# Order of the first loads, positions prepared by quarters, one projection quarter moved ahead of the second unit, and the copies of transposed norm tiles given to two engines

**Profile.** One profiled execution on the slowest core, in us unless ns is written; L12 is line 12 of the kernel. 1 busy time (PEld: TensorE's weight loads), 2 busy tenths in 40 slices (PEclk: granted clock), 3 DMA queues, 4 the chain that ended last, 5 costly groups with the idle time before them and its releaser, 6 DMA issues.

```text
span 3653.0 us, 43694 instructions
## 1 busy us (share of the span) xinstructions
PE 3536.3 (97%) x16188; PEld 2285.3 (63%) x16216; DVE 2048.3 (56%) x3467; ACT 1099.5 (30%) x2011; POOL 1112.2 (30%) x1144
## 2 busy tenths in 40 slices
PE   7999999999999999989999799999999999999997
PEld 5665677667667667656666566565666655555554
DVE  6784444444444444455666877643443355788865
ACT  2443322222222232211111144333332234444420
POOL 4455343444444344412222355310100011112211
PEclk9999999999999999999999899999999999999998
DMA  4001000000000000100000100010010000111101
GB/s 184 30 1 41 1 30 1 30 1 29 26 4 30 1 30 1 35 16 12 23 12 28 36 13 1 1 51 12 22 33 1 1 12 24 35 35 46 35 18 46
DMA packets 83598, 90.05 MB, mean 25 GB/s; under 512 B 28321, under 2 KB 59425, under 8 KB 82753
## 3 DMA queue, kind: packets, MB, share of 16 engines
q1 hardware_dynamic: 83392, 87.28, 7.8%
HBM read 83.07 MB, written 4.19 MB: 24 GB/s over the span
## 4 chain that ended last, share of the span: by engine, by line
PE 90%; DVE 6%; issue 2%; ACT 1%; POOL 1%; DMA 0%; SPq 0%; DVEq 0%; POOLq 0%; another core or an unknown queue 0%; ACTq 0%
PE pp L1662 43%; PE ou L1816 11%; PE ou L1662 6%; PE sc L1662 5%; PE ou L1897 5%; PE ou L1928 5%; PE sc L1743 3%; PE tr L1761 3%; PE ou L1778 2%; PE ou L1795 1%; PE sc L1750 1%; PE sc L1732 1%; DVE small L1459 1%; PE sc L1861 1%; PE tr L1830 1%
## 5 line engine op out<-in xcount | busy, mean ns | idle before, releaser
L1662 PE MATMUL pp<-HT,W 128*128 128x512 f32 (+2 forms) x3904 | 1327.8, 493 | 23.8 <-DMA HT<-x_T 13.9
L1662 PEld LDWEIGHTS pp<-HT,W 128*128 128x128 f32 (+1 forms) x3904 | 632.1, 190 | 590.2 <-issue 581.7
L994 POOL TENSOR_TENSOR E<-E,small 128x512 f32<-128x512 f32 x256 | 264.1, 1052 | 1129.1 <-DVE small L1355 1129.1
L966 POOL TENSOR_TENSOR SW<-SW,AUX 128x512 f32<-128x512 f32 x160 | 203.6, 1273 | 382.2 <-ACT SW L1104 382.1
L1103 ACT ACTIVATE SW<-pp 64x512 f32<-64x512 f32 x160 | 95.2, 595 | 656.8 <-PE pp L1662 656.8
L1662 PE MATMUL ou<-W,OT 128*128 128x512 f32 x640 | 285.4, 593 | 0.9 <-ACT OT L1248 0.6
L1109 ACT ACTIVATE E<-E 128x512 f32<-128x512 f32 x256 | 160.2, 629 | 404.1 <-DVE E L1461 402.8
L1662 PEld LDWEIGHTS pp<-W,HT 128*128 128x128 f32 x2304 | 267.4, 192 | 17.0 <-issue 15.8
L1662 PE MATMUL pp<-W,HT 128*128 128x128 f32 (+1 forms) x2304 | 269.8, 275 | 0.0
L1404 DVE TENSOR_TENSOR QT<-pp,AUX 128x512 f32<-128x512 f32 x128 | 88.2, 690 | 304.8 <-ACT SW L1104 304.8
L1459 DVE TENSOR_REDUCE small<-sc 128x8 f32<-128x512 f32 (+1 forms) x256 | 175.9, 687 | 85.1 <-PE sc L1732 46.0
(11 more groups left out here) (176 smaller groups left out, 5162.6 us busy)
## 6 DMA issues: line engine op xcount, KB each, us to landing
W<-cross_q SPq DMA_DIRECT2D x8, 1024.0 KB, 5.5
W<-cross_o SPq DMA_DIRECT2D x8, 1024.0 KB, 8.3
HT<-x_T SPq DMA_DIRECT2D x4, 1024.0 KB, 11.6
X<-x_tok SPq DMA_DIRECT2D x4, 1024.0 KB, 15.9
HT<-ctx_T SPq DMA_DIRECT2D x4, 1024.0 KB, 16.0
HT<-ctx_T SPq DMA_DIRECT2D x16, 256.0 KB, 4.7
out<-X SPq DMA_DIRECT2D x4, 1024.0 KB, 4.3
W<-w1T SPq DMA_DIRECT2D x7, 512.0 KB, 3.9
```

The lines of the kernel that those rows point to most:

```text
L966: pool.tensor_tensor(sw3, sw3, sinv, ALU.mult).then_inc(s_swsin, 1)
L994: pool.tensor_tensor(e3, e3, rinv[:, n % 4, 0:blocks].unsqueeze(2).to_broadcast([P, blocks, 512 // blocks]), ALU.mult).then_inc(s_prob, 1)
L1662: ins = pe.matmul(ps, lhsT, rhs, start=i == 0, stop=i == len(pairs) - 1)
```

**Timings so far.**

| | before |
|---|---|
| time, median of 3 runs | 3654.64 us (3654.03 to 3654.65) |
| the profiled execution's own time | 3654.93 us |
| its span in the profile | 3653.0 us |
| TensorE busy (PE) | 3536.3 us, 97% |
| VectorE (DVE) | 2048.3 us, 56% |
| ScalarE (ACT) | 1099.5 us, 30% |
| GpSimd (POOL) | 1112.2 us, 30% |
| chain that ended last, by engine | PE 90%, DVE 6%, issue 2%, ACT 1%, POOL 1% |

**Computes.**

```python
def _L0_xattn_ref(query, key, value, position_ids, src_mask, Wq, Wk, Wv, Wo):
    ...
    cos_t, sin_t = _rope_tables(MAX_POS, D, ROPE_THETA)
    cos = cos_t[position_ids][:, None]
    sin = sin_t[position_ids][:, None]
    q = q * cos + _rotate_half(q) * sin
    k = k * cos + _rotate_half(k) * sin
    ...
x = _layernorm(x + _L0_attn_ref(x, L0_attn_Wq, L0_attn_Wk, L0_attn_Wv, L0_attn_Wo), axis=-1)
x = _layernorm(x + _L0_xattn_ref(x, ctx_4096, ctx_4096, pos_BxS2, mask_BxSxS2_ik0, L0_xattn_Wq, L0_xattn_Wk, L0_xattn_Wv, L0_xattn_Wo), axis=-1)
x = _layernorm(x + _L0_ffn_ref(x, L0_ffn_c1_w, L0_ffn_c2_w, L0_ffn_w1, L0_ffn_w2t), axis=-1)
x = _layernorm(x + _L1_attn_ref(x, L1_attn_Wq, L1_attn_Wk, L1_attn_Wv, L1_attn_Wo), axis=-1)
x = _layernorm(x + _L1_xattn_ref(x, ctx_4096, L1_xattn_Wq, L1_xattn_Wk, L1_xattn_Wv, L1_xattn_Wo), axis=-1)
x = _layernorm(x + _L1_ffn_ref(x, L1_ffn_gate_q, L1_ffn_gate_absmax, L1_ffn_up_q, L1_ffn_up_absmax, L1_ffn_down_q, L1_ffn_down_absmax), axis=-1)
```

**Patch.** Four things are changed together. The first loads come in another order: 128 columns of x, the query weights in four pieces, the key and value weights and the small rotary table, then the rest of the first group of x, the constants and last the positions; the first quarter's projection waits for its own 128 columns alone, and TensorE no longer waits for the constants ahead of everything but ahead of the first scores. The three VectorE operations on the positions, formerly two times over 1024 positions at the start, are made in each POS step for its 512. The third projection quarter (index 2) goes between the scores of the first and the second unit, where it formerly came after the transposes of the first. Of the four copies in an LNT step, ScalarE keeps tiles 0 and 2 and VectorE takes 1 and 3; the readers wait for the last two. The rotary table of the positions and the first output weights still come between the first and the second group of x.

```diff
--- before.py
+++ after.py
@@ -271,7 +271,7 @@
             ln = self.pending.pop(0)
             if not ln.final:
                 s = self.add("LNT", group=ln.group, n=ln.n, stage=ln.stage)
-                s.tr = self.use("tr", ("act",), TILES)
+                s.tr = self.alternate("tr", TILES)
                 self.turned[ln.n] = s
 
     def need(self, task):
@@ -288,13 +288,16 @@
         self.scores(units[0])
         if normed:
             self.after(normed)
+        if units[0].task.stage == 0:
+            self.quarter(*quarters[2])
+            quarters[2] = None
         for k, u in enumerate(units):
             if k + 1 < len(units):
                 self.scores(units[k + 1])
             else:
                 before_last()
             self.turn(u)
-            if k % 2 == 0 and k // 2 + 2 < len(quarters):
+            if k % 2 == 0 and k // 2 + 2 < len(quarters) and quarters[k // 2 + 2]:
                 self.quarter(*quarters[k // 2 + 2])
             if k % 2 and k >= 3:
                 v = units[k - 3]
@@ -581,8 +584,10 @@
         amask = KR[:, 512:1536].bitcast(U16)
         mask_raw = PT[:, :, :].rearrange("p a n -> p (a n)").bitcast(I32)
         cosT, sinT = AUX[:, 0:TOK], AUX[:, TOK:2 * TOK]
+        SUMf = SUM[:, :, :, :].rearrange("p a b n -> p (a b n)")
         posi = W[:, 5120:5120 + 2048].bitcast(I32)
         posf = W[:, 5120:5120 + 2048]
+        wrap = SUMf[:, 0:GT]
         onehot = W[:, 7168:8192].rearrange("p (r n) -> p r n", r=2)
         ptab = W[:, 8192:8192 + 512].rearrange("p (k n) -> p k n", k=4)
         iota = W[:, 9216:9220]
@@ -590,7 +595,6 @@
         paired = HT[:, :, :].rearrange("p c (b e s) -> p c b e s", e=2, s=SEQ)
         OTf = OT[:, :, :].rearrange("p a n -> p (a n)")
         PTf = PT[:, :, :].rearrange("p a n -> p (a n)")
-        SUMf = SUM[:, :, :, :].rearrange("p a b n -> p (a b n)")
         Ef = E[:, :, :].rearrange("p a n -> p (a n)")
         SWf = SW[:, :, :].rearrange("p a n -> p (a n)")
         VBf = VB[:, :, :].rearrange("p a n -> p (a n)")
@@ -685,6 +689,7 @@
         s_ptab = sem("rope_table_loaded")
         s_x = sem("x_loaded")
         s_ht = [sem(f"xT_{g}_loaded") for g in range(GROUPS)]
+        s_x0 = sem("first_quarter_of_xT_loaded")
         s_ctx = sem("ctxT_loaded")
         s_paired = [sem(f"paired_context_{g}_loaded") for g in range(GROUPS)]
         s_w = [sem("weights_even_loaded"), sem("weights_odd_loaded")]
@@ -751,7 +756,7 @@
         n_sets = sum(s for _, k, s in STAGES if k != "ffn1")
         for w in range(n_sets):
             _, kind, _ = set_kind(w)
-            dma_count[w % 2] += 16 * (2 if kind == "ffn0" else 4 if w else 3)
+            dma_count[w % 2] += 16 * (2 if kind == "ffn0" else 4 if w else 6)
             loaded[w] = dma_count[w % 2]
 
         stage3 = [t for t in cross_tasks if t.stage == 3]
@@ -769,6 +774,14 @@
                     eng.wait_ge(by_act[ring], u.act)
                 if u.dve is not None:
                     eng.wait_ge(by_dve[ring], u.dve)
+
+        def turned_tile(st, i, u):
+
+            b = st.group * GB + 2 * i
+            if st.stage < 3:
+                return (HT[:, :, TOK + b * SEQ:TOK + (b + 2) * SEQ],
+                        bank("tr", u)[:, :].rearrange("p (c n) -> p c n", c=KC))
+            return paired[:, :, b:b + 2, 1, :], bank("tr", u)[:, :].rearrange("p (c b s) -> p c b s", c=KC, b=2)
 
         def before(task):
             return cross_tasks[task.n - 1]
@@ -792,10 +805,19 @@
 
         @block.sync
         def _(sp):
-            sp.dma_start(posi, pos.to_broadcast([P, TOK])).then_inc(s_pos, 16)
+            sp.dma_start(HT[:, :, TOK:TOK + P], x_T[:, 0:P].rearrange("(c p) n -> p c n", p=P)).then_inc(s_x0, 16)
+            for c in range(KC):
+                sp.dma_start(W[:, c * 512:(c + 1) * 512], hd_w[0][0][c * P:(c + 1) * P, :]).then_inc(s_w[0], 16)
+            sp.dma_start(W[:, 2048:2560].rearrange("p (c n) -> p c n", c=KC),
+                         hd_w[0][1].rearrange("(c p) n -> p c n", p=P)).then_inc(s_w[0], 16)
+            sp.dma_start(W[:, 2560:3072].rearrange("p (c n) -> p c n", c=KC),
+                         hd_w[0][2].rearrange("(c p) n -> p c n", p=P)).then_inc(s_w[0], 16)
+            sp.dma_start(rope16[:, :, :], consts["rope16"]).then_inc(s_const, 16)
+            sp.dma_start(HT[:, :, TOK + P:TOK + GT],
+                         x_T[:, P:GT].rearrange("(c p) n -> p c n", p=P)).then_inc(s_ht[0], 16)
             for dst, name in ((ident[:, :], "ident"), (causal[:, :], "causal"), (own_head, "own_head"), (iota, "iota")):
                 sp.dma_start(dst, consts[name]).then_inc(s_const, 16)
-            sp.dma_start(rope16[:, :, :], consts["rope16"]).then_inc(s_const, 16)
+            sp.dma_start(posi, pos.to_broadcast([P, TOK])).then_inc(s_pos, 16)
 
             def load_set(w):
                 stage, kind, sub = set_kind(w)
@@ -819,8 +841,7 @@
                 sp.dma_start(q, dq_[:, sub * width:(sub + 1) * width].rearrange("(c p) n -> p c n", p=P)).then_inc(s, 16)
                 sp.dma_start(k, dk[:, sub * head:(sub + 1) * head].rearrange("(c p) n -> p c n", p=P)).then_inc(s, 16)
                 sp.dma_start(v, dv[:, sub * head:(sub + 1) * head].rearrange("(c p) n -> p c n", p=P)).then_inc(s, 16)
-                if w:
-                    sp.dma_start(o, do[sub * width:(sub + 1) * width, :].rearrange("(j p) n -> p j n", p=P)).then_inc(s, 16)
+                sp.dma_start(o, do[sub * width:(sub + 1) * width, :].rearrange("(j p) n -> p j n", p=P)).then_inc(s, 16)
 
 
             def load_codes(m):
@@ -861,13 +882,13 @@
                     sp.dma_start(paired[:, c, group * GB:(group + 1) * GB, 0, :],
                                  src.rearrange("p (b s) -> p b s", s=SEQ)).then_inc(s_paired[group], 16)
 
-            load_set(0)
             for g in range(GROUPS):
-                if g == 1:
+                if g == 0:
                     sp.dma_start(ptab, consts["ptab"].rearrange("(k p) n -> p k n", p=P)).then_inc(s_ptab, 16)
 
                     sp.dma_start(weights(HD16, 0)[3],
                                  hd_w[0][3].rearrange("(j p) n -> p j n", p=P)).then_inc(s_first_o, 16)
+                    continue
                 sp.dma_start(HT[:, :, TOK + g * GT:TOK + (g + 1) * GT],
                              x_T[:, g * GT:(g + 1) * GT].rearrange("(c p) n -> p c n", p=P)).then_inc(s_ht[g], 16)
             for t in range(GROUPS):
@@ -1247,15 +1268,9 @@
                             src = src[:, :, 0:3, :]
                         act.activation(dst, src, ACT.Copy).then_inc(by_act["ou"], 1)
                 if st.kind == "LNT":
-                    for i, u in enumerate(st.tr):
+                    for i, u in list(enumerate(st.tr))[::2]:
                         act.wait_ge(full["tr"], u.n + 1)
-                        b = st.group * GB + 2 * i
-                        if st.stage < 3:
-                            dst = HT[:, :, TOK + b * SEQ:TOK + (b + 2) * SEQ]
-                            src = bank("tr", u)[:, :].rearrange("p (c n) -> p c n", c=KC)
-                        else:
-                            dst = paired[:, :, b:b + 2, 1, :]
-                            src = bank("tr", u)[:, :].rearrange("p (c b s) -> p c b s", c=KC, b=2)
+                        dst, src = turned_tile(st, i, u)
                         act.activation(dst, src, ACT.Copy).then_inc(by_act["tr"], 1)
                 if st.kind == "F1":
                     task = st.task
@@ -1292,13 +1307,6 @@
                 dve.wait_ge(s, n)
 
 
-            dve.wait_ge(s_pos, 16)
-            wrap = onehot.rearrange("p r n -> p (r n)")
-            for i in range(2):
-                part = slice(i * 1024, (i + 1) * 1024)
-                then_wait(dve.tensor_scalar(wrap, posi[:, part], 0.0, float(POSITIONS), ALU.is_lt, ALU.mult), s_posf, 3 * i + 1)
-                then_wait(dve.tensor_tensor(posf[:, part], posi[:, part], wrap, ALU.add), s_posf, 3 * i + 2)
-                then_wait(dve.tensor_scalar(posf[:, part], posf[:, part], 0.0, POSITIONS - 1.0, ALU.max, ALU.min), s_posf, 3 * i + 3)
             dve.wait_ge(s_const, 5 * 16)
             dve.wait_ge(s_init, 3 + PAIRS)
             dve.tensor_copy(causal_b[:, :], causal[:, :]).then_inc(s_cb, 1)
@@ -1357,6 +1365,11 @@
             late_tail = None
             for st in steps:
                 if st.kind == "POS":
+                    dve.wait_ge(s_pos, 16)
+                    at, part = 3 * st.group, slice(st.group * GT, (st.group + 1) * GT)
+                    then_wait(dve.tensor_scalar(wrap, posi[:, part], 0.0, float(POSITIONS), ALU.is_lt, ALU.mult), s_posf, at + 1)
+                    then_wait(dve.tensor_tensor(posf[:, part], posi[:, part], wrap, ALU.add), s_posf, at + 2)
+                    then_wait(dve.tensor_scalar(posf[:, part], posf[:, part], 0.0, POSITIONS - 1.0, ALU.max, ALU.min), s_posf, at + 3)
                     for k in range(4):
                         n = 4 * st.group + k
```

(20 more changed lines are left out.)

**Predicted.** The prediction took TensorE, busy for 97% of the span, as the bound, with gains only where it stands still. Terms of -6, -2, +5 and -2 us summed to -5 us, giving 3649.6 us, range 3639 to 3660.

**Outcome.** New time over old: 1.0134, so slower.

The changed kernel takes 3704.38 us (median of 4 runs, 3702.77 to 3705.3) where the kernel before takes 3654.64 us: a ratio of 1.0134, with a 95% interval of 1.0118 to 1.0150. It is slower by about 50 us; the profiled execution took 3703.79 us, its span is 3702.0 us. The prediction was 3649.6 us, in a range of 3639 to 3660.

The account below looks back on a forecast made before the run.

Parts of the forecast that it names:

- a gain of 2 us over the 20 norm steps: Norm copies: two engines in turn halve a wait where VectorE is free, longer last-tile waits elsewhere; -2 us for 20 steps.
- the strongest way to the other side: Norm steps: VectorE reaches its copies behind a neighbouring norm's statistics; 0.6 us lost per step, 3664 us; slower had chance 0.11.
- half of the durations: POS steps: preparing positions adds some 1.3 us ahead of each one-hot matrix, straight onto the path; +5 us.
- -6 us for the loads: Kernel start: TensorE's 13.9 us wait for x shrinks to about 8, as the first quarter needs 1.84 MB; -6 us.
- -2 us for the quarter: Between the first two units: a projection quarter fills TensorE's wait of up to 3.1 us, part comes back; -2 us.

**Why the prediction was wrong.**

**The main cause is the copies of the norm tiles by VectorE.** The prediction gave the two engines in turn a gain of 2 us over the 20 norm steps. Given to the kernel before alone, they cost 45 us (3698.43 for 3653.25 us, the kernel before as measured beside it); taken out of the changed kernel, they give back 43 us, and the rest of the change costs about 4. A norm step has two PSUM banks for four tiles, so the fourth transpose needs the copy of the second tile, and that copy is now an instruction in VectorE's queue, behind whatever stands there. The worst step in the timeline of the changed kernel, TensorE's part (start and length in us, the instruction, and in brackets the idle time before it with what ended it):

```profile
1595.66 1.09 PE L1851 MATMUL tr<-ident,X 128*128 128x128 f32 x8
1597.36 0.66 PE L1851 MATMUL tr<-ident,X 128*128 128x128 f32 x4 [0.61 <-ACT HT L1274]
1604.69 1.12 PE L1851 MATMUL tr<-ident,X 128*128 128x128 f32 x4 [6.68 <-DVE HT L1561]
1605.74 1.89 PE L1682 MATMUL pp<-HT,E 128*16 128x512 f32 x2
```

VectorE's part of the same timeline:

```profile
1598.78 0.69 DVE L1497 TENSOR_TENSOR SUM<-OT,SUM 128x512 f32<-128x512 f32 x1
1599.38 1.89 DVE L1577 TENSOR_TENSOR X<-X,VR 128x512 f32<-128x512 f32 x3
1601.31 2.47 DVE L1586 BATCH_NORM_STATS2 small<-X 128x6 f32<-128x512 f32 x4
1603.69 0.37 DVE L1589 BATCH_NORM_AGGREGATE small<-small 128x2 f32<-128x6 f32 x4
1603.97 0.67 DVE L1561 COPY HT<-tr 128x512 f32<-128x512 f32 x1
```

The transposes of the first two tiles end at 1596.75 us. VectorE copies the second one at 1603.97, right behind the sums and the statistics of the next norm, without a pause in between; TensorE stands for 6.68 us. In the kernel before ScalarE made this copy, and the four tiles took TensorE 2.8 us where they now take 10.1:

```profile
1586.09 1.09 PE L1830 MATMUL tr<-ident,X 128*128 128x128 f32 x8
1587.79 1.15 PE L1830 MATMUL tr<-ident,X 128*128 128x128 f32 x8 [0.61 <-ACT HT L1259]
```

That it is the place in the queue and not the copy was tested on the seven steps where such work stands directly ahead: with the copies moved ahead of it in VectorE's order, and nothing else changed, TensorE's wait for them falls from 28.1 to 7.7 us and the kernel from 3704 to 3685 us. Some 28 us over the kernel with ScalarE's copies remain, about 9 of them in the norm steps and 6 in a new wait of TensorE for sums that the moved copies now delay; the rest of these 28 us was not taken apart. The Trainium skill (PSUM — Partial Sum Buffer, Engine vs sequencer instructions) says of the queues of ScalarE, VectorE and GpSimd that they "are strict FIFO"; the trace agrees, with 7 us between the tile and its copy.

The step of the prediction that failed is this term, -2 us for all 20 steps: it set waits halved where VectorE is free against longer waits where VectorE is behind other work, and gave the second too little. As the strongest way to the other side the prediction named the mechanism that came, VectorE reaching its copies behind the statistics of a neighbouring norm, but at 0.6 us a step, 3664 us in all. In the trace the 20 steps together grow by 32 us, 1.6 us a step, and nearly three quarters of that falls on seven of them. Both prices were one average for 20 steps that differ. In the kernel before VectorE works for 7.2 us without a pause, from 1587.28 to 1594.50 us, on the sums and statistics that now stand ahead of the copy shown above, so its size could have been read there. The 56% for which VectorE is busy over the span do not tell of such a place: from 1597 to 1605 us of the changed kernel it is busy for 7.57 of 8 us.

**The rest of those 43 to 45 us, some 11 to 13 us, lies outside the norm steps, and TensorE's clock is at least a part of it.** During the wait of 6.68 us the granted clock falls to 0.50, the lower of its two levels, 1.2 instead of 2.4 GHz, and it stays there for 3.5 us of the work behind the wait. The window of the changed kernel (from and to, length, busy PE, PEld, DVE, ACT and POOL, granted clock, DMA share, GB/s):

```profile
1601.40:1608.20 6.80, 3.51 (x7) 1.15 (x8) 3.93 (x10) 0.00 (x0) 1.25 (x2) 0.50 0.00 0
```

Over the whole trace the granted clock is at 0.50 for 113 us in the changed kernel and for 76 us with ScalarE's copies back, for 99 us with the copies in turn alone and for 68 us in the kernel before. These are 30 to 37 us more by the copies. The POS products below lose 1.7 us in a stretch of 3.4 us at 0.50; at that rate 30 to 37 us cost at most 15 to 19 us, an estimate from these rows, and less where TensorE stands still in them. Between the end of the seventh and the start of the eighth norm step, with a stretch at 0.50 from 1649.1 to 1655.9 us, TensorE falls back by another 2.4 us. No run changed the clock alone.

**The positions cost 12.5 us, not 5.** The prediction put half of the durations that the three operations had at the start, 1.3 us, into each of the four POS steps and took the rest as it was. Alone in the kernel before, this part costs 12.5 us (3665.79 for 3653.25, 8 to 17 us by the interval): in its trace TensorE's waits for the one-hot matrix grow by 8.7 us and the products behind them by 4.0 us. Two things were missed. The operations took 2.2 to 2.8 us and not 1.3: at the start GpSimd had finished its last instruction at 2 us, and in the POS steps it multiplies at the same time. The first POS step in the timeline of the changed kernel, VectorE's part:

```profile
41.17 0.70 DVE L1370 TENSOR_SCALAR SUM<-W 128x512 f32<-128x512 int32 x1
41.91 1.41 DVE L1371 TENSOR_TENSOR W<-W,SUM 128x512 f32<-128x512 int32 x1
43.36 0.72 DVE L1372 TENSOR_SCALAR W<-W 128x512 f32<-128x512 f32 x1
```

GpSimd's part:

```profile
40.55 2.23 POOL L1015 TENSOR_TENSOR E<-E,small 128x512 f32<-128x512 f32 x2 [2.53 <-DVE small L1363]
42.74 1.06 POOL L974 TENSOR_TENSOR KR<-KR,small 128x256 f32<-128x256 f32 x1
```

The last operation takes 0.72 us beside GpSimd here; in the second step, where GpSimd's last product has ended half a microsecond earlier, it takes 0.43. The operations that make the one-hot matrix show the same in the second POS step of the kernel before, where GpSimd's last product ends at 71.63 us:

```profile
70.32 1.59 DVE L1370 TENSOR_SCALAR W<-W 128x512 f32<-128x512 f32 x2
72.44 0.49 DVE L1370 TENSOR_SCALAR W<-W 128x512 f32<-128x512 f32 x1 [0.53 <-PE pp L1672]
```

In the changed kernel they come after GpSimd's work, and the first two take 0.88 us together instead of 1.59, so that a part of the added time comes back there. The Trainium skill (SBUF — State Buffer, Who interferes with whom) says that VectorE and GpSimd share a pair of SBUF ports, and that a `tensor_scalar` and an operation with two SBUF inputs can contend for it; the durations agree in direction, and no run here took GpSimd's work away. The second thing missed is the clock. The second POS step, TensorE's products in the kernel before and, behind the cut, in the changed kernel, with the granted clock of a window of the latter:

```profile
71.31 3.67 PE L1672 MATMUL pp<-W 128*128 128x512 f32 x8 [1.13 <-DVE W L1370]
...
68.39 5.37 PE L1691 MATMUL pp<-W 128*128 128x512 f32 x8 [3.13 <-DVE W L1383]
...
68.80:72.20 3.40, 3.40 (x5) 1.35 (x4) 0.88 (x2) 0.00 (x0) 0.00 (x0) 0.50 0.00 0
```

Before, the granted clock is 1.00 there. In the changed kernel all three later steps wait 3.13 or 3.14 us and take 5.37 us. With the positions alone in the kernel before, all three wait as long, but one of them takes 3.67 us, so the clock does not fall behind every such wait.

**The first loads and the moved quarter gained somewhat less than predicted.** The prediction had -6 us for the loads, a first wait of about 8 us, and -2 us for the quarter. The first wait went from 13.9 to 9.7 us, 4.2 and not 6: the last of the six weight loads lands at 9.7 us. By then 2.5 MB had moved, at 260 GB/s, and not only the 1.84 MB that the first quarter needs, so loads issued behind them moved at the same time. The two parts together can be read where the changed kernel with ScalarE's copies and the kernel with the positions alone reach the first norm step, 6.6 and 12.8 us later than before: 6.2 us earlier by the loads and the quarter. At the first projection these two are 4.9 us apart (waits of 9.3 and 14.2 us), so 1 to 2 us are the quarter's. The granted clock between 30 and 40 us is 1.00, for 0.83 before, but the stretch at 0.50 has only moved: from 20 to 60 us the clock is 0.91 in both kernels.

So the predicted terms -6, -2, +5 and -2 (loads, quarter, positions, copies) were in the traces and runs about -4 to -5, -1 to -2, +12 and +44 us: the signs of three held, the fourth was wrong in sign and decides the result.

**What to carry to other kernels.**

Work given to a second engine to relieve the first is worth what its place in the second engine's queue allows, not what that engine's busy share suggests: list, for every place where it lands, what stands ahead of it in that queue, above all where a small ring of buffers makes TensorE wait for it. Moving it ahead in that queue helps, but delays what it passes. Work taken out of an engine's idle start and put ahead of a product on the path can cost its full length, and the length is to be taken from a place where the same other engines run. When TensorE is the bound, price a new wait of several microseconds with the clock that may fall behind it.

**What the runs showed of the hardware that was not expected.**

VectorE's operations on 512 positions took 0.70 to 0.85, 0.98 to 1.41 and 0.43 to 0.72 us, in part as long as those on 1024 (0.69, 1.22 and 0.69 us), where GpSimd worked at the same time. GpSimd's product for the key blocks was longer there too, 1.06 us beside the slowest of them, where its mean in the first 110 us of the kernel before is 0.67 us. Behind the same wait of 3.13 us eight products took 5.37 us in some POS steps and 3.67 us in another.
